# Decays, table loads, router transposes and attention's means moved between slots of a four-layer sequence kernel

## The chip, the cores and the metric

The kernel runs on one core of a Trainium2 chip. The metric is the device time of one launch in microseconds (us). Before the change three runs took 3055.7, 3059.55 and 3059.56 us: the median is 3059.55 us.

## What is computed

The input is x of shape (4, 1024, 128) in float32: 4 sequences, 1024 time steps, 128 features. Four stages follow one another, each with its residual and a layer norm:

```python
x = layernorm(x + mamba(x))     # 256 channels x 16 states, scanned over time
x = layernorm(x + moe16(x))     # 16 experts of 64, top 2, and a shared one of 352
x = layernorm(x + attention(x)) # LSTM of 20 units, then Gaussian weights
x = layernorm(x + moe4(x))      # 4 layers, each 4 experts of 512, top 2, exact GELU
```

The third stage matters here. An LSTM runs over time and gives for each step three non-negative weights w and a width sigma. A second recurrence gives the mean, `mu = w0 * mu_before + w1 / 1024 + w2 * (j + 1) / 1024`. Step j then takes the average of the earlier steps i with weights exp(-(i/(j+1) - mu)^2 / (2 sigma^2)), normalized, and the result is normalized over its features.

A layer of the fourth stage takes router logits, chooses two of four experts and turns the choice into a row of four weights per token (`comb`). Its experts are matmul, GELU, matmul; the four results are weighted with `comb` and added.

## The kernel before

**Tiling and periods.** Time is cut into 8 chunks of 128 steps; with the 4 sequences a tile is 128 features x 512 columns. The stages work on different chunks at once. In period i (0 to 8) the LSTM works on chunk i, attention and the four expert layers (`layer1_*`) on chunk i-1, the 16-expert layer (`layer0_*`) on chunk i+1, and the Mamba scan on chunk i+2. Ahead of period 0 an opening does the first two Mamba chunks. There is no LSTM in period 8, no `layer0` from period 7 on, and no Mamba scan from period 6 on.

**Slots.** A period is a list of slots, written by `period()`. Every engine has a program of its own, but all are made by the same slot loop; each stage is a generator, and a `yield` ends its part of a slot. An engine works strictly through its list, so the order inside a slot is the engine's order. In each slot comes first one LSTM step: TensorE `gates` (L907), ScalarE tanh (L917, L918), VectorE `keep`, `add_c`, `cell` (L931 to L937), ScalarE tanh of the cell (L921), VectorE `hist` (L942), which the next step's matmul reads. A period has 128 such steps, so 1024 in all. Then come the parts of `layer1`, `layer0`, the scan, and at last the decays ("burst").

**A layer of stage four** takes 23 slots (`LAYER`), counted o = 0 to 22. In o = 0 the mean (TensorE) is subtracted (VectorE, L372) and the router logits are made; in o = 1 ScalarE squares (L362); the variance matmuls (L347) stand in TensorE's o = 2; GpSimd's power, the broadcast of the reciprocal deviation (L354, o = 4) and `xhat` (L381, o = 4) follow. VectorE's choice of experts (L402 to L428) lies in o = 0, 1 and 3. In o = 4 TensorE transposes `comb1` into one half of `p_hid` (L646), ScalarE copies it out (L708), and then loads the table for GELU (L709). From o = 5 on there are 16 up-matmuls (v = 0 to 15, L658), 16 GELUs (L716) and, two slots later, 16 down-matmuls (L668). SyncE writes `combT1` to HBM in o = 5 (L1415) and loads it back, broadcast, in o = 6 (L1421); VectorE weights the experts (L822) from v = 6 on. In o = 20 ScalarE loads the table for Exp (L719), in the three first layers of the periods 1 to 5.

**Decays.** The Mamba scan needs exp(delta * a), an Exp on 128x508 on ScalarE (L1242), 32 per chunk. In the periods 1 to 5 they are made eight per layer: one in o = 22, two each in o = 0, 1, 2, one in o = 3. The scans (L1210) and products (L1219) on VectorE lie in o = 6 to 21; `layer0` advances in the other slots only.

**Attention.** Its first slots on VectorE: slot 0 `mw[0]` (L727), slot 1 `mw[1]` (L730), slot 2 the product with the steps (L734) and the saved mean (L738), slot 3 the addition (L741), slot 4 four scans of 128 columns (L745) and L750, slot 5 L753 and L756. Near its end one slot holds four `bn_stats` (L790), four `bn_aggr` (L795) and L798; GpSimd's power (L884) follows.

Of the kernel before, what the change touches and what calls it, by code (L numbers as in the profile page):

```python
# [10 lines left out]
P = 128  # L11
# [31 lines left out]
def body(nc, A, ctx, sem, out):  # L43
# [537 lines left out]
    def layer1_pe(q):  # L581
# [7 lines left out]
        for g in range(4):  # L589
            if g >= 2:  # L590
                pe.wait_ge(mup_taken, q * 4 + (g - 1))
            nc.tensor.matmul(p_hid[:, g % 2, :], w_mub[:, g, :], hist[:, q % 2, :, :], start=True, stop=True).then_inc(mup_done, 1)
            yield
# [36 lines left out]
        for l in range(L):  # L630
# [10 lines left out]
            for s_ in range(5):  # L641
                next(ln)
                if s_ == 4:
                    pe.wait_ge(g_comb, n + 1)
                    for j in range(B):
                        mm = nc.tensor.transpose(p_hid[0:E1, 1, j * P:(j + 1) * P], comb1[:, j, :], ident[:, :])  # L646
                    mm.then_inc(g_combT, 1)
                yield
            pe.wait_ge(n1.out_done, q * NL + l + 1)
            for v in range(UN + 2):  # L650
                if v < UN:
                    if v >= 2:
                        pe.wait_ge(g_gelu, n * UN + v - 1)
                    if v == 1:
                        pe.wait_ge(g_combT_taken, n + 1)
                    if v % FB == 0:
                        pe.wait_ge(w1_loaded[v // FB], 16 * (n + 1))
                    nc.tensor.matmul(p_hid[:, v % 2, :], w1[:, v // FB, (v % FB) * P:(v % FB + 1) * P], xhat[:, :],  # L658
                                     start=True, stop=True).then_inc(g_h, 1)
                if v >= 2:  # L660
# [12 lines left out]
    def layer1_act(q):  # L673
# [23 lines left out]
        for l in range(L):  # L697
            n = q * L + l
            ln = norm_act(n1, q * NL + l)
            for s_ in range(5):  # L700
# [3 lines left out]
                if s_ == 4:  # L704
                    act.wait_ge(g_combT, n + 1)
                    if n:
                        act.wait_ge(g_comb_stored, 16 * n)
                    nc.scalar.copy(combT1[:, :], p_hid[0:E1, 1, :]).then_inc(g_combT_taken, 1)  # L708
                    act.preload_act_table(ACT.Gelu)  # L709
                yield  # L710
            for v in range(UN + 2):
                if v < UN:
# [5 lines left out]
                    if v == UN - 1 and l < L - 1 and q + 3 < NCH:  # L718
                        act.preload_act_table(ACT.Exp)  # L719
# [3 lines left out]
    def layer1_dve(q):  # L723
# [10 lines left out]
        nc.vector.scalar_tensor_tensor(out=mdrive[:, :].rearrange("p (b t) -> p b t", b=B),  # L734
                                       in0=p_hid[:, 0, :].rearrange("p (b t) -> p b t", b=B), scalar=0.0,
# [7 lines left out]
        dve.wait_ge(m_step, q * 3 + 1)  # L743
        for j in range(B):
            mm = nc.vector.tensor_tensor_scan(mu[:, j, 1:CH + 1], tile(mw[:, 0, :], j), tile(mdrive, j), mu[:, j, 0:1],  # L745
                                              ALU.mult, ALU.add)
        mm.then_inc(mu_done, 1)
# [4 lines left out]
        dve.wait_ge(m_step, q * 3 + 2)  # L752
# [7 lines left out]
        dve.wait_ge(m_step, q * 3 + 3)  # L760
# [30 lines left out]
        mm.then_inc(st_done, 1)  # L791
        dve.wait_ge(st_done, q + 1)
# [6 lines left out]
        yield  # L799
# [55 lines left out]
    def layer1_pool(q):  # L855
# [24 lines left out]
        yield  # L880
        yield
        yield
        pool.wait_ge(vt_done, q + 1)
        nc.gpsimd.tensor_tensor(rstd_t[:, :], vtok[:, :], minus_half[:, :], ALU.pow).then_inc(rs_done, 1)  # L884
        for _ in range(4):
            yield
# [515 lines left out]
    def layer1_sp(q):  # L1402
# [52 lines left out]
    def period(i, of, soft):  # L1455
# [28 lines left out]
        while slot < total or (u < NCH and done["leave"] <= LEAVE) or (u + 1 < NCH and done["pre"] <= PRE) \  # L1484
                or (i == 0 and done["fold"] <= fold_slots):
            next(lstm, None)
            if layer1:
                next(layer1, None)
            o = (slot - att) % LAYER
# [10 lines left out]
            if u < NCH:  # L1500
# [73 lines left out]
    with nc.Block() as block:  # L1574
# [33 lines left out]
        def _(pe):  # L1608
            pe.wait_ge(prep_p, 12)

            def start():
                pe.wait_ge(loaded, 11 * 16)
                pe.wait_ge(loaded_w, 9 * 16)
                pe.wait_ge(prep_v, 3)
# [13 lines left out]
        def _(dve):  # L1628
# [10 lines left out]
            def start():  # L1639
# [4 lines left out]
                dve.wait_ge(prep_v, 2)  # L1644
# [81 lines left out]
```

## Time and profile before

| | |
|---|---|
| median of three runs | 3059.55 us |
| the profiled execution | 3062.91 us, its span 3061.1 us |
| TensorE busy | 2498.1 us, 82% |
| VectorE busy | 1894.9 us, 62% |
| ScalarE busy | 1388.8 us, 45% |
| GpSimd busy | 1010.2 us, 33% |
| mean granted TensorE clock | 0.834 |

In the profile PE is TensorE, DVE VectorE, ACT ScalarE, POOL GpSimd, SP SyncE. A busy share is a mean over stretches with different limits, so the timeline of single slots says more. The time between two `hist` (L942) is the length of a slot.

### The profile page before, as it was taken

Reading aid. Unit: us, or ns where it says so; the run is one execution under the profiler, and the core shown is the slowest. Engines: PE = TensorE matmul, PEld = TensorE weight load, DVE = VectorE, ACT = ScalarE, POOL = GpSimd, SP = SyncE. Lnnn points to the kernel's source line nnn. Section 1 sums busy time; section 2 is a strip of 40 time slices with the busy share of each in tenths; the row PEclk is TensorE's granted clock in tenths of the full one; section 3 lists DMA queues with packets and bytes.
Section 4 is the critical chain, followed back from the end, with each engine's and each line's share of the span. In section 5 each row is a group of like instructions: output and inputs, shape, how many; then the busy total and the mean of one; then the engine's idle time right before and its main releaser. Section 6 shows DMA issues by size and latency. Waiting matters only on the chain.

```text
span 3061.1 us, 31112 instructions
## 1 busy us (share of the span) xinstructions
PE 2498.1 (82%) x7376; PEld 1267.5 (41%) x7376; DVE 1894.9 (62%) x6569; ACT 1388.8 (45%) x4624; POOL 1010.2 (33%) x913
## 2 busy tenths in 40 slices
PE   5677864388887998689978989699978996899598
PEld 1233442254434444444435444444444444444444
DVE  5575785467766777577756776577765555444422
ACT  3323333345544554455545554455534444344233
POOL 4343463135432554244513543244520002000200
PEclk8797556579986999699977999699968996799599
DMA  3232331012320332023211321123201210111021
GB/s 121 84 87 73 111 100 39 0 61 97 94 63 28 96 100 63 29 85 100 90 39 51 100 80 59 30 80 97 90 14 58 69 59 14 42 60 59 11 83 59
DMA packets 111776, 204.74 MB, mean 67 GB/s; under 512 B 14799, under 2 KB 24422, under 8 KB 111592
## 3 DMA queue, kind: packets, MB, share of 16 engines
q1 hardware_dynamic: 111592, 202.75, 22.0%
q8 instruction: 59, 0.97, 0.1%
q14 instruction: 125, 1.02, 0.1%
HBM read 195.36 MB, written 7.34 MB: 66 GB/s over the span
## 4 chain that ended last, share of the span: by engine, by line
PE 40%; DVE 29%; ACT 16%; issue 8%; POOL 1%; DVEq 0%; POOLq 0%; ACTq 0%
PE p_hid L658 8%; PE p_turn L907 6%; DVE state L1210 6%; ACT cell_t L921 4%; PE p_misc L668 4%; DVE cell L937 3%; DVE add_c L934 3%; PE p_acc L668 3%; DVE weighed L1219 3%; DVE p_turn L931 2%; ACT decay L1242 2%; DVE hist L942 2%; ACT cand L918 2%; PE p_gate L465 2%; PE p_hid L957 1%
## 5 line engine op out<-in xcount | busy, mean ns | idle before, releaser
L907 PEld LDWEIGHTS p_turn<-hist,w_hh 22*128 22x128 f32 x2048 | 365.4, 221 | 1087.8 <-DVE hist L942 972.9
L907 PE MATMUL p_turn<-hist,w_hh 22*128 22x4 f32 x2048 | 451.1, 288 | 402.5 <-DVE hist L942 383.2
L658 PE MATMUL p_hid<-xhat,w 128*128 128x512 f32 x1024 | 574.1, 644 | 0.1
L921 ACT ACTIVATE cell_t<-cell 20x4 f32<-20x4 f32 x1024 | 207.7, 203 | 701.4 <-DVE cell L937 701.4
L1137 POOL TENSOR_TENSOR drive<-du,rows 128x512 f32<-128x512 f32 x256 | 456.1, 1782 | 66.4 <-DVE p_turn L1210 28.5
L931 DVE SCALAR_TENSOR_TENSOR p_turn<-p_turn,cell 20x4 f32<-20x4 f32 x1024 | 170.6, 167 | 478.5 <-ACT p_turn L917 455.3
L716 ACT ACTIVATE hid<-p_hid,b1f 128x512 f32<-128x512 f32 x512 | 351.9, 687 | 234.8 <-PE p_misc L668 146.0
L388 POOL TENSOR_TENSOR n_rstd<-n_var,minus_half 128x4 f32<-128x4 f32 x56 | 62.1, 1110 | 1090.5 <-DVE n_var L376 1090.5
L1156 POOL TENSOR_TENSOR y<-y,weighed 128x512 f32<-128x512 f32 x192 | 242.7, 1264 | 424.0 <-DVE weighed L1219 423.5
L942 DVE SCALAR_TENSOR_TENSOR hist<-p_turn,cell_t 20x4 f32<-20x4 f32 x1024 | 162.6, 159 | 275.7 <-ACT cell_t L921 275.7
L917 ACT ACTIVATE p_turn<-p_turn 96x4 f32<-96x4 f32 x1024 | 157.9, 154 | 355.3 <-PE p_turn L907 352.5
L1210 DVE TENSOR_TENSOR_SCAN state<-decay,drive 128x512 f32<-128x512 f32 x192 | 275.5, 1435 | 7.0 <-ACT decay L1242 1.1
L668 PE MATMUL p_acc<-hid,w 128*128 128x512 f32 x512 | 272.8, 616 | 0.0
L668 PE MATMUL p_misc<-hid,w 128*128 128x512 f32 x512 | 261.4, 592 | 0.0
L918 ACT ACTIVATE cand<-p_turn 32x4 f32<-32x4 f32 x1024 | 171.8, 168 | 24.9
L937 DVE SCALAR_TENSOR_TENSOR cell<-p_turn,add_c 20x4 f32<-20x4 f32 x1024 | 157.9, 154 | 35.3
L658 PEld LDWEIGHTS p_hid<-xhat,w 128*128 128x128 f32 x1024 | 159.2, 190 | 41.8 <-issue 26.9
L934 DVE SCALAR_TENSOR_TENSOR add_c<-p_turn,cand 20x4 f32<-20x4 f32 x1024 | 155.0, 151 | 31.6
L1219 DVE TENSOR_TENSOR weighed<-state,rows 128x512 f32<-128x512 f32 x208 | 147.5, 709 | 2.8 <-PE p_hid L1171 0.5
L668 PEld LDWEIGHTS p_misc<-hid,w 128*128 128x128 f32 x512 | 97.3, 190 | 122.5 <-issue 75.6
L668 PEld LDWEIGHTS p_acc<-hid,w 128*128 128x128 f32 x512 | 93.1, 191 | 98.0 <-issue 58.1
L1171 PE MATMUL p_hid<-weighed,ident 128*128 128x512 f32 x128 | 83.8, 748 | 59.1 <-DVE weighed L1219 58.8
(220 smaller groups left out, 3389.0 us busy)
## 6 DMA issues: line engine op xcount, KB each, us to landing
rows<-rows_dram SPq DMA_DIRECT2D x128, 512.0 KB, 5.1
w<-w_dram SPq DMA_DIRECT2D x128, 256.0 KB, 2.6
w<-in_w2T SPq DMA_DIRECT2D x128, 256.0 KB, 2.6
comb_b<-comb_dram SPq DMA_DIRECT2D x64, 512.0 KB, 4.6
rows<-comb_dram SPq DMA_DIRECT2D x128, 128.0 KB, 2.9
w<-in_w1T SPq DMA_DIRECT2D x16, 256.0 KB, 2.7
w_dram<-w SPq DMA_DIRECT2D x16, 256.0 KB, 2.2
out_xT<-result SPq DMA_DIRECT2D x8, 256.0 KB, 2.5
```

The source lines that it names most:

```text
L658: nc.tensor.matmul(p_hid[:, v % 2, :], w1[:, v // FB, (v % FB) * P:(v % FB + 1) * P], xhat[:, :], start=True, stop=True).then_inc(g_h, 1)
L668: nc.tensor.matmul((p_misc1, p_acc1)[e % 2][:, :], w2[:, e, f, :], hid1[:, w % 2, :], start=(f == 0), stop=(f == FB - 1)).then_inc(g_y, 1)
L716: nc.scalar.activation(hid1[:, v % 2, :], p_hid[:, v % 2, :], ACT.Gelu, bias=b1f[:, l * UN + v:l * UN + v + 1]).then_inc(g_gelu, 1)
L907: nc.tensor.matmul(gate_bank(i)[:, :, t:t + 1], w_hh[:, :], before, start=False, stop=False, skip_group_check=True).then_inc(gates_done, 1)
L918: nc.scalar.activation(cand[:, :], gate_bank(i)[96:128, :, t:t + 1].rearrange("p b o -> p (b o)"), ACT.Tanh)\
L921: nc.scalar.activation(cell_t[64:64 + PE_, :], cell[32:32 + PE_, :], ACT.Tanh, scale=0.5).then_inc(cell_tanh, 1)
L934: nc.vector.scalar_tensor_tensor(out=add_c[32:32 + PE_, :], in0=gate(0), scalar=1.0, in1=cand[0:PE_, :], op0=ALU.add, op1=ALU.mult).then_i ...
L937: nc.vector.scalar_tensor_tensor(out=cell[32:32 + PE_, :], in0=gate(32), scalar=0.5, in1=add_c[32:32 + PE_, :], op0=ALU.mult, op1=ALU.add) ...
L1137: nc.gpsimd.tensor_tensor(flat(drive[:, n % 2, :, :]), du[:, j, :], rows[:, (u * S + s_) % ROWS, 0, :], ALU.mult).then_inc(driven, 1)
L1156: nc.gpsimd.tensor_tensor(y[:, j, :], y[:, j, :], weighed[:, n % 2, :], ALU.add).then_inc(y_summed, 1)
L1210: nc.vector.tensor_tensor_scan(state_tile(u, k), flat(decay_tile(u, k)), flat(drive[:, n % 2, :, :]), 0.0, ALU.mult, ALU.add).then_inc(sca ...
L1219: nc.vector.tensor_tensor(weighed[:, n % 2, :], state_tile(u, k), rows[:, (u * S + s_) % ROWS, 1, :], ALU.mult).then_inc(weighed_done, 1)
```

## The change

1. **Decays first.** The decays of a slot are issued right behind the LSTM step, ahead of `layer1` and `layer0`.
2. **Table load for Exp** from o = 20 (behind the last GELU) to o = 21.
3. **Transposes of the choice** from o = 4 to o = 5, behind the first up-matmul, and into `p_acc1`; the copy from o = 4 to o = 6, behind the second GELU; the wait for the copy from v = 1 to the first down-matmul into `p_acc1` (v = 6). SyncE's store and its broadcast loads come a slot later. The table load for GELU stays in o = 4.
4. **Attention's means.** 1/T is multiplied into the weights once. TensorE makes the projections in the order 0, 2, 1, 3; the addition is joined to the max (one operation on 128x512 fewer per chunk), and the four scans lie in two slots.
5. **Statistics.** `bn_aggr` and the addition of epsilon come a slot behind `bn_stats`; GpSimd's power follows a slot later.

```diff
@@ mamba/attention means: TensorE @@
-        for g in range(4):
-            if g >= 2:
-                pe.wait_ge(mup_taken, q * 4 + (g - 1))
-            nc.tensor.matmul(p_hid[:, g % 2, :], w_mub[:, g, :], ...
+        for k, g in enumerate((0, 2, 1, 3)):
+            if k >= 2:
+                pe.wait_ge(mup_taken, q * 4 + (k - 1))
+            nc.tensor.matmul(p_hid[:, k % 2, :], w_mub[:, g, :], ...
@@ layer1_pe @@
-                if s_ == 4:
-                    pe.wait_ge(g_comb, n + 1)
-                    for j in range(B):
-                        mm = nc.tensor.transpose(p_hid[0:E1, 1, j * P:(j + 1) * P], comb1[:, j, :], ident[:, :])
-                    mm.then_inc(g_combT, 1)
...
-                    if v == 1:
-                        pe.wait_ge(g_combT_taken, n + 1)
...
+                if v == 0:
+                    pe.wait_ge(g_comb, n + 1)
+                    for j in range(B):
+                        mm = nc.tensor.transpose(tile(p_acc1, j)[0:E1, :], comb1[:, j, :], ident[:, :])
+                    mm.then_inc(g_combT, 1)
...
+                    if f == 0 and e == 1:
+                        pe.wait_ge(g_combT_taken, n + 1)
@@ layer1_act @@
                 if s_ == 4:
-                    act.wait_ge(g_combT, n + 1)
-                    if n:
-                        act.wait_ge(g_comb_stored, 16 * n)
-                    nc.scalar.copy(combT1[:, :], p_hid[0:E1, 1, :]).then_inc(g_combT_taken, 1)
                     act.preload_act_table(ACT.Gelu)
...
-                    if v == UN - 1 and l < L - 1 and q + 3 < NCH:
-                        act.preload_act_table(ACT.Exp)
+                if v == 1:
+                    act.wait_ge(g_combT, n + 1)
+                    if n:
+                        act.wait_ge(g_comb_stored, 16 * n)
+                    nc.scalar.copy(combT1[:, :], p_acc1[0:E1, :]).then_inc(g_combT_taken, 1)
+                if v == UN and l < L - 1 and q + 3 < NCH:
+                    act.preload_act_table(ACT.Exp)
@@ layer1_dve @@
-        nc.vector.tensor_scalar(mw[:, 1, :], p_hid[:, 1, :], 0.0, 1.0 / T, ALU.max, ALU.mult).then_inc(mup_taken, 1)
-        yield
-        dve.wait_ge(mup_done, q * 4 + 3)
         dve.wait_ge(steps_loaded[q % 2], 16 * (q // 2 + 1))
         nc.vector.scalar_tensor_tensor(out=mdrive..., in0=p_hid[:, 1, :]..., in1=steps..., op0=ALU.max, op1=ALU.mult)
         nc.vector.tensor_copy(mu[:, :, 0:1], mu[:, :, CH:CH + 1]).then_inc(mup_taken, 1)
         yield
+        dve.wait_ge(mup_done, q * 4 + 3)
+        dve.wait_ge(mup_taken, q * 4 + 2)
+        nc.vector.scalar_tensor_tensor(out=mdrive[:, :], in0=p_hid[:, 0, :], scalar=0.0, in1=mdrive[:, :],
+                                       op0=ALU.max, op1=ALU.add).then_inc(mup_taken, 1)
+        yield
         dve.wait_ge(mup_taken, q * 4 + 4)
-        nc.vector.tensor_tensor(mdrive[:, :], mdrive[:, :], mw[:, 1, :], ALU.add).then_inc(m_step, 1)
-        yield
-        for j in range(B):  (four scans)
+        mu_scan((0, 1))
+        yield
+        mu_scan((2, 3)).then_inc(mu_done, 1)
...
         mm.then_inc(st_done, 1)
+        yield
         dve.wait_ge(st_done, q + 1)
...
         nc.vector.tensor_scalar(vtok[:, :], mv..., EPS, None, ALU.add).then_inc(vt_done, 1)
         yield
-        yield
@@ layer1_sp @@
-                if w == 0:
+                if w == 1:
                     sp.wait_ge(g_combT_taken, n + 1)
                     sp.dma_start(comb1_dram[n % 2], combT1[:, :]).then_inc(g_comb_stored, 16)
-                if w == 1:
+                if w == 2:
                     sp.wait_ge(g_comb_stored, 16 * (n + 1))
@@ period @@
             next(lstm, None)
+            o = (slot - att) % LAYER
+            if u < NCH and layer1 and att - 1 <= slot < tail - 2:
+                for _ in range({22: 1, 0: 2, 1: 2, 2: 2, 3: 1}.get(o, 0)):
+                    next(burst, None)
             if layer1:
                 next(layer1, None)
-            o = (slot - att) % LAYER
...
-                if layer1 and att - 1 <= slot < tail - 2:
-                    for _ in range({22: 1, 0: 2, 1: 2, 2: 2, 3: 1}.get(o, 0)):
-                        next(burst, None)
@@ preparation, VectorE @@
+                nc.vector.tensor_scalar(w_mu[:, 1:2], w_mu[:, 1:2], 1.0 / T, None, ALU.mult).then_inc(prep_v, 1)
```

## Rows read from the trace of the kernel before

**Rows 1.** The page: busy time, granted clock in 40 slices, the chain by engine.

```profile
PE 2498.1 (82%) x7376; PEld 1267.5 (41%) x7376; DVE 1894.9 (62%) x6569; ACT 1388.8 (45%) x4624; POOL 1010.2 (33%) x913
...
PEclk8797556579986999699977999699968996799599
...
PE 40%; DVE 29%; ACT 16%; issue 8%; POOL 1%; DVEq 0%; POOLq 0%; ACTq 0%
```

**Rows 2.** Groups by line: shapes, count | busy us, mean ns | idle before, releaser.

```profile
L719 ACT ACT_TABLE_LOAD x15 | 19.2, 1283 | 0.3
...
L708 ACT COPY combT<-p_hid 4x512 f32<-4x512 f32 x32 | 18.4, 575 | 24.8 <-PE p_hid L646 24.2
...
L646 PE MATMUL p_hid<-ident,comb 128*4 128x128 f32 x128 | 21.8, 299 | 0.0
...
L741 DVE TENSOR_TENSOR mdrive<-mdrive,mw 128x512 f32<-128x512 f32 x8 | 5.5, 692 | 0.3
...
L745 DVE TENSOR_TENSOR_SCAN mu<-mw,mu,mdrive 128x128 f32<-128x128 f32 x32 | 14.0, 500 | 0.3
...
L795 DVE BATCH_NORM_AGGREGATE mv<-stats 128x2 f32<-128x6 f32 x32 | 3.0, 156 | 0.3
```

**Rows 3.** Timeline (start, length in us): o = 20 and 21 with the Exp table load.

```profile
1422.19 0.16 DVE L942 SCALAR_TENSOR_TENSOR hist<-p_turn,cell_t 20x4 f32<-20x4 f32 x1 [0.27 <-ACT cell_t L921]
...
1423.12 1.28 ACT L719 ACT_TABLE_LOAD   x1
...
1425.51 0.16 DVE L942 SCALAR_TENSOR_TENSOR hist<-p_turn,cell_t 20x4 f32<-20x4 f32 x1 [0.27 <-ACT cell_t L921]
...
1427.27 0.17 DVE L931 SCALAR_TENSOR_TENSOR p_turn<-p_turn,cell 20x4 f32<-20x4 f32 x1
```

**Rows 4.** Timeline: o = 20 of the next layer, which has no load.

```profile
1537.68 0.16 DVE L942 SCALAR_TENSOR_TENSOR hist<-p_turn,cell_t 20x4 f32<-20x4 f32 x1 [0.27 <-ACT cell_t L921]
...
1540.11 0.16 DVE L942 SCALAR_TENSOR_TENSOR hist<-p_turn,cell_t 20x4 f32<-20x4 f32 x1 [0.27 <-ACT cell_t L921]
```

**Rows 5.** Timeline: o = 0 and 1 of a layer whose o = 0 has `silu`.

```profile
1373.85 0.60 ACT L517 ACTIVATE silu<-p_gate 128x512 f32<-128x512 f32 x1 [1.22 <-PE p_gate L465]
1374.47 1.33 ACT L1242 ACTIVATE decay<-delta,a_neg 128x508 f32<-128x508 f32 x2
...
1375.70 0.15 ACT L917 ACTIVATE p_turn<-p_turn 96x4 f32<-96x4 f32 x1
...
1376.68 0.63 ACT L362 ACTIVATE esig<-mdrive 128x512 f32<-128x512 f32 x1
...
1377.22 1.31 ACT L1242 ACTIVATE decay<-delta,a_neg 128x508 f32<-128x508 f32 x2
1377.37 0.97 PEld L347 LDWEIGHTS p_acc<-mean_w,esig 128*128 128x128 f32 x8 [0.17 <-ACT esig L362]
```

**Rows 6.** Stretches o = 2 to 5: length, busy PE, PEld, DVE, ACT, POOL, clock, DMA.

```profile
1434.20:1445.10 10.90, 9.66 (x43) 5.64 (x43) 7.53 (x38) 8.46 (x23) 2.96 (x3) 1.00 0.02 3
1492.10:1503.40 11.30, 9.64 (x42) 5.58 (x42) 7.35 (x37) 8.87 (x24) 2.46 (x3) 1.00 0.02 4
1376.90:1387.30 10.40, 9.64 (x42) 5.62 (x42) 7.44 (x38) 8.45 (x23) 2.46 (x3) 1.00 0.08 25
```

**Rows 7.** Timeline: o = 4 in period 3, ScalarE behind its copy.

```profile
1442.58 1.28 ACT L709 ACT_TABLE_LOAD   x1
...
1443.88 0.15 ACT L917 ACTIVATE p_turn<-p_turn 96x4 f32<-96x4 f32 x1
```

**Rows 8.** Timeline: o = 4 in period 7.

```profile
2792.33 0.58 ACT L708 COPY combT<-p_hid 4x512 f32<-4x512 f32 x1 [1.90 <-PE p_hid L646]
```

**Rows 9.** Stretches of whole layers, period 3 and period 4 (columns as in Rows 6).

```profile
1369.50:1428.10 58.60, 52.75 (x163) 24.56 (x162) 44.85 (x148) 32.62 (x110) 30.40 (x26) 1.00 0.33 99
...
1703.60:1764.20 60.60, 55.43 (x164) 25.79 (x163) 44.96 (x148) 33.03 (x110) 30.79 (x26) 0.95 0.34 96
```

**Rows 10.** The page: DMA issues, size and median time to landing.

```profile
comb_b<-comb_dram SPq DMA_DIRECT2D x64, 512.0 KB, 4.6
```

More of the change, by code:

```diff
@@ L588, in layer1_pe @@
         pe.wait_ge(xm_done, min(q + 3, NCH))
-        for g in range(4):
-            if g >= 2:
-                pe.wait_ge(mup_taken, q * 4 + (g - 1))
-            nc.tensor.matmul(p_hid[:, g % 2, :], w_mub[:, g, :], hist[:, q % 2, :, :], start=True, stop=True).then_inc(mup_done, 1)
+        for k, g in enumerate((0, 2, 1, 3)):
+            if k >= 2:
+                pe.wait_ge(mup_taken, q * 4 + (k - 1))
+            nc.tensor.matmul(p_hid[:, k % 2, :], w_mub[:, g, :], hist[:, q % 2, :, :], start=True, stop=True).then_inc(mup_done, 1)
             yield
@@ L729, in layer1_dve @@
         dve.wait_ge(mup_done, q * 4 + 2)
-        nc.vector.tensor_scalar(mw[:, 1, :], p_hid[:, 1, :], 0.0, 1.0 / T, ALU.max, ALU.mult).then_inc(mup_taken, 1)
-        yield
-        dve.wait_ge(mup_done, q * 4 + 3)
         dve.wait_ge(steps_loaded[q % 2], 16 * (q // 2 + 1))
         nc.vector.scalar_tensor_tensor(out=mdrive[:, :].rearrange("p (b t) -> p b t", b=B),
-                                       in0=p_hid[:, 0, :].rearrange("p (b t) -> p b t", b=B), scalar=0.0,
+                                       in0=p_hid[:, 1, :].rearrange("p (b t) -> p b t", b=B), scalar=0.0,
                                        in1=steps[:, q % 2, 0:1, :].to_broadcast([P, B, CH]),
@@ L739, in layer1_dve, with mu_scan @@
         yield
-        dve.wait_ge(mup_taken, q * 4 + 4)
-        nc.vector.tensor_tensor(mdrive[:, :], mdrive[:, :], mw[:, 1, :], ALU.add).then_inc(m_step, 1)
-        yield
[L743 to L747, printed above, removed]
+        dve.wait_ge(mup_done, q * 4 + 3)
[3 more added lines that the diff above has]
+        yield
+        dve.wait_ge(mup_taken, q * 4 + 4)
+        def mu_scan(js):
+            for j in js:
+                mm = nc.vector.tensor_tensor_scan(mu[:, j, 1:CH + 1], tile(mw[:, 0, :], j), tile(mdrive, j), mu[:, j, 0:1],
+                                                  ALU.mult, ALU.add)
+            return mm
+        mu_scan((0, 1))
+        yield
+        mu_scan((2, 3)).then_inc(mu_done, 1)
         dve.wait_ge(esig_done, q + 1)
@@ L751, in layer1_dve @@
         yield
-        dve.wait_ge(m_step, q * 3 + 2)
+        dve.wait_ge(m_step, q * 2 + 1)
         nc.vector.tensor_tensor(at_a[:, :].rearrange("p (b t) -> p b t", b=B), mw[:, 1, :].rearrange("p (b t) -> p b t", b=B),
@@ L759, in layer1_dve @@
         dve.wait_ge(ab_done, q + 1)
-        dve.wait_ge(m_step, q * 3 + 3)
+        dve.wait_ge(m_step, q * 2 + 2)
         for i in range(q + 3):
@@ L879, in layer1_pool @@
         nc.gpsimd.tensor_tensor(rnorm[:, :], ss[:, :], minus_half[:, :], ALU.pow).then_inc(rn_done, 1)
-        yield
-        yield
-        yield
+        for _ in range(4):
+            yield
         pool.wait_ge(vt_done, q + 1)
         nc.gpsimd.tensor_tensor(rstd_t[:, :], vtok[:, :], minus_half[:, :], ALU.pow).then_inc(rs_done, 1)
-        for _ in range(4):
+        for _ in range(3):
             yield
@@ L1613, in start @@
                 pe.wait_ge(loaded_w, 9 * 16)
-                pe.wait_ge(prep_v, 3)
+                pe.wait_ge(prep_v, 4)
             of = dict(pre=mamba_pre_pe, scan=mamba_scan_pe, leave=mamba_leave_pe, fold=fold_pe, layer0=layer0_pe, layer1=layer1_pe, lstm=lstm_pe, fill=fill_pe)
@@ L1644, in start @@
                 dve.wait_ge(prep_v, 2)
+                nc.vector.tensor_scalar(w_mu[:, 1:2], w_mu[:, 1:2], 1.0 / T, None, ALU.mult).then_inc(prep_v, 1)
+                dve.wait_ge(prep_v, 3)
                 nc.vector.tensor_copy(w_mub[:, :, :], w_mu[:, :].rearrange("p (n o) -> p n o", o=1).to_broadcast([PE_ + 2, 4, P]))\
```

## The prediction

> **What bounds the kernel now.** I read the page first [rows 1]. No engine is full: TensorE is busy for 82% of the span, and the chain that ended last goes 40% over TensorE, 29% over VectorE and 16% over ScalarE, with every engine in turn. The chain hops like this because of the LSTM: 1024 steps, each through TensorE, ScalarE, VectorE, ScalarE, VectorE, with the rest of the work between them in a fixed order. So the unit of account is the slot, from one `hist` to the next, and a slot ends late for the engine whose other work stands longest in front of its next LSTM instruction. The timeline shows which: in o = 20 of a layer with a table load the slot takes 1425.51 - 1422.19 = 3.32 us, and the load alone is 1.28 of it [rows 3]; the same slot of the layer without a load takes 2.43 us [rows 4]. The groups by line give sizes and counts [rows 2], the stretches tell how much room TensorE has [rows 6]. A removed operation is worth something only in a slot that its engine ends.
>
> **The change, part by part.**
>
> *The Exp table load, from o = 20 to 21.* It runs 15 times [rows 2]. In o = 20 it stands behind a GELU and ends the slot: 3.32 - 2.43 = 0.89 us each [rows 3, 4]. In o = 21 there is no GELU. VectorE has an addition and a product there, and its next `keep` starts at 1427.27, 1.6 us after `hist` ended at 1425.67 [rows 3]. ScalarE's last LSTM operation releases `hist`, so it is free at 1425.51, and a load of 1.28 ends at 1426.8; with the tanh of 0.15 [rows 5] `keep` could start at 1427.0, ahead of 1427.27. VectorE covers the load with 0.3 us to spare. Gain 15 x 0.89 = 13.4 us. Bounds: 13.4 with full cover; none if the load costs as much in the new slot.
>
> By the Trainium skill, "ScalarE: Activation LUTs", section "What ACT_TABLE_LOAD costs", each switch also pays a drain, about 2.66 us in all; the load moved to o = 21 would then end 1.1 us past the cover and eat the gain. The trace speaks against it: from the start of a load to the start of the tanh right behind it are 1443.88 - 1442.58 = 1.30 us [rows 7].
>
> *Attention's means.* One operation of 0.69 us per chunk goes, 8 x 0.69 = 5.5 us [rows 2]. The four scans (14.0 / 8 = 1.75 us) stand with two other operations in slot 4; half of them, 0.87, moves to slot 3, where 0.69 is freed. Slot 3 gets 0.2 longer, slot 4 0.9 shorter: 0.7 per chunk if VectorE ends both. VectorE is 62% busy over all [rows 1], but in slot 4 it has these scans and two wide operations, so I take the whole 5.5 (bounds: 0 if TensorE ends them at its low clock, 7.0 where slot 3 is ended by ScalarE anyway). The new order of the projections costs nothing: every consumer still stands one slot behind its matmul. The added 1/T multiply is one small operation before period 0. *Statistics:* `bn_aggr` (3.0 / 8 = 0.38) with an addition leaves a slot that VectorE ends for one with room: 0.3 us per chunk, 2.5 in all (bounds 0 and 4.5). GpSimd's power has one slot less before its reader, over 1 us, about what it needs; if it is late the 2.5 is gone. Together 8 us.
>
> *Decays first, and the transposes, at a layer's start.* These must be taken together. In 20 layer starts (periods 1 to 5) the decays now stand ahead of `silu` and of the square.
> (a) Where o = 0 holds a `silu` (about one layer in three, as `layer0` goes through its units in steps of three slots and makes seven per layer), ScalarE waits 1.22 us for `p_gate`, then does silu, then two decays, and the tanh starts at 1375.70 behind them [rows 5]. With the decays in the wait, the tanh follows silu: 1.2 us gained.
> (b) In o = 1 the square now stands behind two decays, 1.31 us [rows 5]. For ScalarE the sum of the slot is the same. But TensorE's variance matmuls wait for the square (they start 0.06 after it [rows 5]), and behind them stand `layer0`'s matmuls, a filler and the LSTM's own `gates`. TensorE's program now stops 1.3 us longer.
> (c) In o = 4 the copy (0.57 [rows 2]) leaves the front of the table load; there the load directly precedes the tanh, 1442.58 to 1443.88 [rows 7]. But the transposes (21.8 / 32 = 0.68 us per layer [rows 2]) stay on TensorE, a slot later.
> What comes out is what TensorE allows from the variance matmuls to the first heavy slot: its work there is unchanged, and its idle time is 10.90 - 9.66 = 1.24, 11.30 - 9.64 = 1.66 and 10.40 - 9.64 = 0.76 us in the three positions of `layer0` [rows 6]. The start moves by 1.31: +0.1, -0.35 and +0.55 us; the third is the one with silu in o = 0 and gains 1.2 there, so -0.65. Over 20 layer starts, 7 x 0.1 - 7 x 0.35 - 6 x 0.65 = -5.7 us. Bounds: 20 x -0.57 = -11.4 less 6 x 1.2, about -19, if TensorE's wait is harmless; 20 x 1.31 = +26 if all of it comes through.
> The copy in o = 6 (0.57) lies beside a scan on VectorE in periods 1 to 5. SyncE's load is now issued in o = 7 and lands in 4.6 us [rows 10]; its first reader stands in o = 11, four slots of 58.60 / 23 = 2.55 us [rows 9] or 10 us later. Even with a slot for the store ahead of it, it is covered. If that cover went, VectorE would hold the LSTM for what is missing.
>
> *Periods 6 to 8.* No decays, so only (c). In period 7 TensorE is late in o = 4: the copy waits 1.90 us for the transposes before it runs 0.58 [rows 8]; all that leaves the path to the table load, and TensorE then pays for the transposes a slot later: bounds 0 and 2.5 us per layer, taken 1.0. Period 6 has TensorE full again behind it: 0.2. In period 8 nothing covers the chain transposes, copy, load, first GELU: 0.57 and 0.68 leave it, I take 0.9 per layer (bounds 0 and 1.3). 4 x (1.0 + 0.2 + 0.9) = 8.4 us; with part of it lost to refills, 8.
>
> **The sum.** 13.4 + 8 + 5.7 + 8 = 35 us. The profiled execution took 3062.9 us (span 3061.1 and 1.8 around it), so 3027.8; it stands 3.4 us above the median, hence 3024.5 us.
>
> **The rivals.**
> *TensorE's clock falls at the layer starts (slower than before).* One mechanism: the square behind two decays leaves TensorE waiting 1.3 us more in o = 1, and the clock goes to 1.2 GHz there. The trace knows such falls: of two layers of the same work the one at a mean clock of 0.95 took 60.60 us, the one at 1.00 took 58.60 [rows 9]. If all 20 layer starts pay the 1.31 (26 us, in place of the 5.7 gained) and the 13 or so that are free of it now pay 2.0 each (26 us), the other 29.4 of gain are outweighed: -29.4 + 52 = +23, 3082 us. It decides once a layer start costs more than 29.4 / 20 = 1.5 us. For it: the low clock stands in many slices of [rows 1]. Against: the longest wait of TensorE at a layer's end, in o = 20, goes with the load.
> The Trainium skill, "TensorE: Matmul & The Clock Gate", section "Part 1: The HAM clock gate (the "warmup" mystery)", says an idle TensorE drops to 1.2 GHz and a busy one regains 2.4; both levels stand in [rows 9] as 0.95 and 1.00 of means, and which way this change tips it no row shows.
> *The clock falls vanish.* With o = 20 shorter, TensorE is busier before each boundary; I count about 7 such falls at the layer starts, of which one stands in [rows 9], at 2.0 us each: 14 us more gain, 3010 us.
> *The load costs the same in o = 21.* Then 13.4 is lost: 3038 us. Against: the 0.3 us of cover.
> *TensorE takes everything but the load back.* The gains of attention and the layer starts end in its queue, since it leads the chain with 40% [rows 1], and the load keeps half: 35 - 29 = 6 us, 3054 us: it is the case nearest to no change.
>
> **How the numbers follow.** The forecast has 0.53, own range 3013 to 3034 (the bounds of the three middle terms, not all at one end); falls vanish 0.17; load not covered 0.13; taken back 0.06; clock falls 0.11. For 8 in 10 the range goes from 3004 to 3044: it takes in most of the vanishing case and the uncovered load, and leaves out the last two and a little below. A measurement of this kernel tells 0.2% (6 us) from no change. Faster by more: 0.53 + 0.17 + 0.13 and a part of the fourth, 0.85; slower by more: 0.1; the rest, 0.05, within 0.2%.
>
> **What would show it.** Right: o = 20 at 2.4 us in all layers and o = 21 still at 2.3 to 2.6; the wait of silu ahead of the decays gone; the variance matmuls 1.3 us later behind the cell's tanh, and a first heavy slot that starts no more than 0.6 us later against o = 1; slot 4 of attention 0.9 us shorter. Wrong: low clock in layers of periods 1, 3 and 6 where it now reads 1.00; a tanh behind the Exp load that its `keep` waits for; VectorE waiting for `comb_b`; a total above 3044 or below 3004.

## The result and the profile after

In 15 runs the changed kernel took 3047.8 us (median; 3037.7 to 3061.9), beside 3058.6 us before (3052.5 to 3069.7): ratio 0.9965, interval 0.9953 to 0.9976. It is faster by 10.8 us, 0.35%. The forecast was 3024.5 us, a gain of 35, with a range up to 3044. The profiled execution took 3049.6 us, its span is 3047.8.

The page of the changed kernel, against [rows 1]:

```profile
PE 2512.8 (82%) x7376; PEld 1272.4 (42%) x7376; DVE 1891.7 (62%) x6562; ACT 1384.6 (45%) x4624; POOL 1014.8 (33%) x913
...
PEclk8797556579995999689987999699968996898589
...
PE 41%; DVE 32%; ACT 12%; issue 8%; POOL 1%; DVEq 0%; POOLq 0%; ACTq 0%
```

ScalarE's share of the chain fell from 16% to 12%: its stalls in front of the LSTM went, as meant. But TensorE is busy for 2512.8 us in place of 2498.1 with the same 7376 matmuls. More busy time for the same work means a lower clock. The mean granted clock says so too: 0.829 against 0.834.

The timeline of o = 20 and 21 of a layer (start, length), the answer to [rows 3]:

```profile
1421.39 0.16 DVE L947 SCALAR_TENSOR_TENSOR hist<-p_turn,cell_t 20x4 f32<-20x4 f32 x1 [0.27 <-ACT cell_t L926]
...
1423.79 1.28 ACT L720 ACT_TABLE_LOAD   x1
1423.81 0.16 DVE L947 SCALAR_TENSOR_TENSOR hist<-p_turn,cell_t 20x4 f32<-20x4 f32 x1 [0.27 <-ACT cell_t L926]
...
1425.09 0.15 ACT L922 ACTIVATE p_turn<-p_turn 96x4 f32<-96x4 f32 x1
...
1425.32 0.17 DVE L936 SCALAR_TENSOR_TENSOR p_turn<-p_turn,cell 20x4 f32<-20x4 f32 x1
...
1426.13 0.16 DVE L947 SCALAR_TENSOR_TENSOR hist<-p_turn,cell_t 20x4 f32<-20x4 f32 x1 [0.27 <-ACT cell_t L926]
```

The slot without the load (o = 20) now takes 1423.81 - 1421.39 = 2.42 us, where it took 3.32. The load begins with the next `hist`, the tanh follows it 1.30 us later, and o = 21 takes 1426.13 - 1423.81 = 2.32 us with the load in it. All 15 pairs of slots are alike: o = 20 fell from 3.32 to 2.42 us, and o = 21 is 2.32 us after the change and was 2.32 or 2.33 in 14 of the 15 before.

The timeline of a layer start (o = 1 and 2) in period 1:

```profile
765.84 0.61 ACT L362 ACTIVATE esig<-mdrive 128x512 f32<-128x512 f32 x1
766.51 0.97 PEld L347 LDWEIGHTS p_acc<-mean_w,esig 128*128 128x128 f32 x8 [1.21 <-ACT esig L362]
766.51 1.05 PE L347 MATMUL p_acc<-mean_w,esig 128*128 128x1 f32 x8 [1.12 <-ACT esig L362]
```

The new wait is where it was expected: TensorE stands still for 1.12 us until ScalarE has squared, since two decays came first.

Whole stretches (length; busy PE, PEld, DVE, ACT, POOL; granted clock; DMA). First before: the last three layers of periods 1 and 3, period 7 from its first layer on, and period 8 from the last LSTM step to the end:

```profile
701.10:874.00 172.90, 157.66 (x487) 73.70 (x486) 134.34 (x443) 96.71 (x324) 89.19 (x74) 1.00 0.30 92
1369.50:1542.40 172.90, 157.61 (x486) 73.81 (x486) 134.32 (x442) 96.73 (x325) 89.26 (x74) 1.00 0.29 90
2617.50:2831.90 214.40, 203.32 (x592) 97.61 (x590) 94.39 (x496) 97.47 (x358) 4.03 (x4) 0.92 0.18 57
2854.90:3061.10 206.20, 171.47 (x486) 89.10 (x486) 57.10 (x173) 67.95 (x100) 25.77 (x22) 0.83 0.17 53
```

Then the same stretches of the changed kernel:

```profile
699.30:874.00 174.70, 161.81 (x488) 74.52 (x487) 135.31 (x442) 96.36 (x324) 89.38 (x74) 0.97 0.29 91
1368.10:1541.80 173.70, 161.75 (x488) 74.96 (x486) 134.41 (x442) 96.43 (x325) 90.05 (x74) 0.97 0.30 90
2599.70:2811.50 211.80, 205.28 (x592) 97.82 (x590) 94.39 (x495) 97.02 (x357) 4.03 (x4) 0.90 0.18 58
2834.50:3047.80 213.30, 176.43 (x486) 92.46 (x486) 56.51 (x172) 67.47 (x100) 25.75 (x22) 0.80 0.16 51
```

Two losses stand in these rows. Layers that ran at a clock of 1.00 now run at 0.97, and although two slots of 0.9 us got shorter in them they take 1.8 and 0.8 us longer. And period 8, which should have gained, takes 7.1 us more at 0.80 in place of 0.83. The LSTM itself ended 20.4 us earlier (2834.5 against 2854.9); period 8 gave 7.1 of that back.

The 15 runs of the changed kernel say how much the clock matters: the fastest, 3037.7 us, had a mean clock of 0.834, the slowest, 3061.9, one of 0.824, and the line through all is -2160 us per unit of clock (correlation -0.94). Below, "at equal clock" is the mean time brought to 0.836 with 2200 us per unit. It is an estimate. The slope through the runs of single kernels lay between 900 and 3300; where a kernel's clock lies 0.007 from its before's (e4, e8, e9), the ends of that range would move its value in the last column by 8 to 9 us.

### The profile page after: what moved, and what is told of

It is laid out like the page before. It is cut to its first block, busy times and chain, and to the rows that moved or that the text cites. A ratio compares the mean times of both kernels' runs of the same rounds, so it can differ in the third digit from the quotient of the medians.

```text
span 3047.8 us, 31113 instructions
## 1 busy us (share of the span) xinstructions
PE 2512.8 (82%) x7376; PEld 1272.4 (42%) x7376; DVE 1891.7 (62%) x6562; ACT 1384.6 (45%) x4624; POOL 1014.8 (33%) x913
## 4 chain that ended last, share of the span: by engine, by line
PE 41%; DVE 32%; ACT 12%; issue 8%; POOL 1%; DVEq 0%; POOLq 0%; ACTq 0%
PE p_hid L651 9%; DVE state L1215 7%; PE p_turn L912 6%; ACT cell_t L926 4%; PE p_misc L668 4%; DVE cell L942 3%; DVE add_c L939 3%; DVE weighed L1224 3%; PE p_acc L668 3%; DVE p_turn L936 2%; DVE terms L828 2%; PE p_gate L465 2%; DVE hist L947 2%; PE p_hid L962 2%; PE p_up L469 1%
## 5 line engine op out<-in xcount | busy, mean ns | idle before, releaser
L651 PE MATMUL p_hid<-xhat,w 128*128 128x512 f32 x1024 | 580.9, 650 | 8.0 <-DVE xhat L381 7.2
```

## The experiments

They were run in four groups, on three chips (e1 to e4 and e10 to e13 on one, e5 to e9 on another, e14 to e17 on the third). In each the kernel before ran beside them; its means were 3060.1 us (23 runs, clock 0.8366), 3066.8 (27, 0.8336), 3068.7 (23, 0.8328) and 3057.4 (9, 0.8372). At equal clock these are 3061.4, 3061.5, 3061.6 and 3060.1: nearly all that differs between the groups is clock. All numbers below are means.

| run | us | clock | against before | ratio, 95% interval | at equal clock |
|---|---|---|---|---|---|
| e1 decays | 3061.1 | 0.8351 | +1.0 | 1.0003, 0.9992 to 1.0014 | -2 |
| e2 Exp load | 3047.8 | 0.8346 | -12.3 | 0.9962, 0.9947 to 0.9976 | -17 |
| e3 transposes | 3063.6 | 0.8323 | +3.5 | 1.0013, 1.0004 to 1.0023 | -6 |
| e4 attention | 3072.2 | 0.8297 | +12.1 | 1.0046, 1.0028 to 1.0064 | -3 |
| e5 changed, decays late | 3044.2 | 0.8325 | -22.6 | 0.9929, 0.9909 to 0.9950 | -25 |
| e6 changed, square first | 3038.0 | 0.8317 | -28.8 | 0.9913, 0.9883 to 0.9943 | -33 |
| e8 changed, fillers | 3061.4 | 0.8263 | -5.4 | 0.9984, 0.9968 to 1.0001 | -21 |
| e9 before, fillers | 3052.3 | 0.8411 | -14.5 | 0.9956, 0.9939 to 0.9973 | +2 |
| e10 changed again | 3052.1 | 0.8277 | -16.6 | 0.9949, 0.9926 to 0.9971 | -28 |
| e11 square first, fillers | 3032.2 | 0.8352 | -36.5 | 0.9876, 0.9854 to 0.9898 | -31 |
| e12 decays late, fillers | 3044.8 | 0.8345 | -23.9 | 0.9917, 0.9896 to 0.9938 | -20 |
| e13 attention, fillers | 3066.7 | 0.8347 | -2.0 | 0.9986, 0.9973 to 0.9999 | +2 |
| e14 as e11, transposes late only to period 6 | 3033.8 | 0.8364 | -23.6 | 0.9924, 0.9912 to 0.9936 | -25 |
| e15 as e11, transposes back | 3030.6 | 0.8396 | -26.8 | 0.9913, 0.9900 to 0.9927 | -22 |
| e16 as e15, attention as before | 3032.1 | 0.8396 | -25.3 | 0.9918, 0.9906 to 0.9931 | -20 |
| e17 as e14, fillers in period 8 | 3029.4 | 0.8406 | -28.0 | 0.9909, 0.9896 to 0.9923 | -21 |

### Each part alone

e1 is the kernel before with this edit:

```diff
             next(lstm, None)
+            o = (slot - att) % LAYER
+            if u < NCH and layer1 and att - 1 <= slot < tail - 2:
+                for _ in range({22: 1, 0: 2, 1: 2, 2: 2, 3: 1}.get(o, 0)):
+                    next(burst, None)
             if layer1:
                 next(layer1, None)
...
-                if layer1 and att - 1 <= slot < tail - 2:
-                    (the burst)
```

> Kernel of before with the decays first alone. Theory A (the clock): of the changed kernel's 15 runs the time falls with the mean granted clock, and its profiled run has low clock in every layer start of the periods 1 and 3, where before had none. The decays ahead of the square let TensorE wait in o = 1 and so cost clock: this part alone is slower or no faster, 0 to +15 us, with a lower mean clock than before (0.834) and low clock in layers of periods 1 and 3. Theory B (sizes): the clock is chance, the part is worth the -5.7 us of the prediction less what o = 3 gained (+0.4 us x 20 = 8): about +2, mean clock as before, no new falls.

e2:

```diff
-                    if v == UN - 1 and l < L - 1 and q + 3 < NCH:
-                        act.preload_act_table(ACT.Exp)
+                if v == UN and l < L - 1 and q + 3 < NCH:
+                    act.preload_act_table(ACT.Exp)
```

> Kernel of before with the Exp table load moved alone. Both theories: 15 x 0.89 = 13.4 us faster, o = 20 at 2.42 in all layers and o = 21 unchanged. Theory A adds: TensorE waits less, so the mean clock is not below 0.834 and the gain is 13 to 20 us. If the load costs as much in its new slot: no change.

e3 holds point 3 of the change as the front's diff shows it (`layer1_pe`, `layer1_act`, `layer1_sp`), and nothing else.

> Kernel of before with the transposes, the copy and SyncE's steps moved alone. In the changed kernel o = 4 is 0.58 us shorter and o = 5 0.5 us longer in periods 1 to 5. Theory B (sizes): the part only moves work from slot to slot, -3 to +3 us in all, and the 8.4 us I put on periods 6 to 8 are not there. Theory A: the square is not delayed here, so TensorE has its 1.2 us of room and keeps the 0.5: -8 to -15 us, with the clock of before.

e4 holds points 4 and 5.

> Kernel of before with attention's means and statistics alone. Both theories: 6 to 9 us faster (one operation of 0.69 us per chunk, and 0.3 to 0.6 for bn_aggr), o-slots of the layers unchanged, clock within 0.002 of 0.834. If the slots are ended by TensorE at its low clock: under 3 us.

Only the Exp load paid, 12.3 us where 13.4 were forecast. The decays alone gave nothing, and the theory that their wait costs clock did not come out of e1. TensorE does wait there for the square (27.4 us in 24 waits of its matmuls, against 3.8 us in 4 before), and the slot behind that wait, from the `hist` of o = 2 to that of o = 3, takes 3.02 us in the mean of the 20 layers, against 2.68 before; o = 0 gains 0.55 us in return. But e1's mean clock is only 0.0015 lower, and low clock did not come to the layers of period 1, as expected. The transposes cost 3.5 us, outside what either theory gave, and attention's part 12.1, a part that removes eight operations and adds only one small one. By their time the parts add up to +4.3 us; the changed kernel has -11. At equal clock they are -2, -17, -6 and -3, together -28, and the changed kernel stands at -28 to -30 by the same reckoning (3031.9 from the 15 runs, -28 in e10). So at equal clock the whole change is worth 5 to 7 us less than the 35 of the sum, with larger misses of both signs in the parts (attention 5 us and decays with transposes 6 under, the Exp load 4 over). What the parts do to TensorE's clock was not in the sum, and it does not add up: alone they lowered it by 0.0015, 0.0020, 0.0043 and 0.0069, together by 0.005 (e10).

The stretches of e4, the last three layers of periods 1 and 3, show where its loss sits, in layers that its edit does not touch:

```profile
699.50:877.20 177.70, 161.93 (x489) 75.08 (x487) 135.23 (x443) 96.70 (x324) 88.54 (x74) 0.98 0.31 90
1373.60:1554.00 180.40, 166.55 (x488) 77.76 (x486) 134.51 (x442) 96.65 (x324) 89.11 (x74) 0.95 0.29 87
```

They took 172.9 us each before, at 1.00.

### The square and the decays

e5 puts all decays back behind `layer0` and the scan (e1's diff reversed, in the changed kernel). e6 puts the square alone back ahead of its two decays:

```diff
-            if u < NCH and layer1 and att - 1 <= slot < tail - 2:
-                (the burst)
+            decay_now = u < NCH and layer1 and att - 1 <= slot < tail - 2
+            if decay_now and o != 1:
+                decay_burst()
             if layer1:
                 next(layer1, None)
+            if decay_now and o == 1:
+                decay_burst()
```

> The changed kernel with the decays back at the end of the slot. At one mean clock (0.836, slope 2200 us per unit of clock from the 15 runs of the changed kernel) the parts were worth -2 (decays), -17 (Exp load), -6 (transposes), -3 us (attention), together -28; the changed kernel stands at -29 by the same reckoning. Theory A (each part is worth its own, the clock takes back): without the decays first this kernel is at -26 at equal clock, and its time is 3060.4 - 26 + 2200 x (0.836 - its clock). Theory B (the parts work against each other in the slots): at equal clock it is better than the changed kernel by 5 us or more.

> The changed kernel with the decays of o = 1 behind the square again, and ahead of layer1 elsewhere. Theory A, in its form 'the wait of TensorE for the square costs the clock': the five layer starts that turn slow in o = 2 no longer do, the mean clock is 0.002 to 0.004 above the changed kernel's and the time 6 to 12 us below its. If the falls have another cause (the end of the layer before, o = 20 to 22): within 3 us of the changed kernel.

e10 is the changed kernel unchanged, beside the kernel before in a later group.

> The changed kernel once more, beside the kernel before and the three others of this group on one chip, so that clocks are compared there. Theory A: the decays ahead of the square cost clock; this kernel then has a mean clock at least 0.004 under the kernel before's, and 10 us or more above the kernel with the square first (it was 3036.7 beside a before of 3068.8). At equal clock it stands 29 us under before again. If the clock differs from chip to chip only: same clock as before, 29 us faster.

With the square first the kernel is 12 us faster against its group's before than the changed kernel in e10 (-28.8 against -16.6), with a clock 0.002 under before's where the changed kernel is 0.005 under. The two stand in different groups and e6 has six runs (3030 to 3056 us), so the 12 us are good to some 10, and at equal clock 5 of them are left. e5 lies between (-22.6). The falls of the clock, seen in the timelines as pairs of 128x512 matmuls that take up to 2.1 us in place of 1.1, stood at 15 and 17 of the 21 later layer starts (layers 2 to 4 of periods 1 to 7) in the two profiles of the changed kernel, at 10 in the kernel before, at 8 in e5 and at 6 in e6. In periods 1 to 5 the falls that begin in o = 2 fit the square: 5 and 9 in the changed kernel, none in e6. Yet e1, which has the same wait, has 8 slow layer starts, none of those of periods 1 to 5 in o = 2, and e2 and e9 have one and two such falls without the wait. The wait makes the clock fall only together with something else in the change; with what was not tested. The same stretches of periods 1 and 3 in e6:

```profile
696.60:867.20 170.60, 157.69 (x487) 73.45 (x486) 135.09 (x443) 96.43 (x325) 89.56 (x74) 1.00 0.31 93
1358.80:1529.70 170.90, 159.09 (x487) 73.94 (x486) 134.40 (x442) 96.38 (x325) 90.14 (x74) 0.99 0.30 91
```

They are 2.3 and 2.0 us shorter than before and 4.1 and 2.8 us shorter than in the changed kernel.

### Fillers

TensorE has free time in o = 21 and 22. e8 (changed kernel) and e9 (kernel before) put one more filler matmul of 256 columns into each, in the periods with an LSTM:

```diff
             if fill and layer1 and att <= slot < tail and 1 <= o <= 3 and slot < CH and i < NCH:
                 fill(CT >> wide)
+            if fill and layer1 and att <= slot < tail and o in (21, 22) and slot < CH and i < NCH:
+                fill(CT // 2, 0)
```

> The changed kernel with one filler matmul of 256 columns more in o = 21 and in o = 22 of every layer of periods 1 to 7 (it writes an unused half of a bank). Most slow layer starts, before and after, turn slow in o = 22. If TensorE's low activity at a layer's end is the cause, the mean clock rises by 0.005 or more and the time falls by 8 to 17 us against the changed kernel, to 3031 to 3040. If the falls come from elsewhere, the fillers cost 0 to 10 us (27 of them where TensorE is not free, 0.5 us each) and the clock stays.

> The kernel of before with the same fillers. Theory A: it gains less than the changed kernel does from them, since fewer of its layer starts are slow (10 of 21 against 15): 5 to 12 us faster than before, and e8 against e9 shows the change's own worth, -24 to -29 us. If the fillers do nothing: as before, and e8 against e9 is the -11 of the result.

The fillers made the kernel before 14.5 us faster, by nothing but clock (0.8411 against 0.8336; at equal clock they cost 2). Its slow layer starts fell from 10 to 5. That is more than the 5 to 12 us expected of e9. The changed kernel they did not help, and with them it is 9 us slower than the kernel before with them: 17 slow layer starts, and all of them now begin in o = 2, 3 or 5, most of them behind the wait for the square, where in the changed kernel many began in o = 22. My expectation for e8 missed: the cause I had named fits the kernel before, and is at most one of two in the changed one. e11 takes both away (e6 and the fillers), e12 the decays altogether (e5 and the fillers), e13 tests attention's part on the filled kernel before:

> The changed kernel, square ahead of the decays in o = 1, and the fillers in o = 21 and 22. In the changed kernel the fillers moved the slow layer starts from o = 22 to o = 2 and 3, where TensorE waits for the square. If that wait is what is left, both together leave few slow layer starts (under 6 of 21), a mean clock 0.005 or more above the kernel before's, and the time is 3020 to 3030, the best of all. If the falls only wander with any edit: clock as before, 3030 to 3045.

> The changed kernel with all decays at the end of the slot, and the fillers. At equal clock it was 25 us under before; with the clock of the filled kernel before (+0.007) 3023 to 3035, some 5 us behind the kernel with the square first (which gains in o = 0). If falls wander: 3040 to 3050.

> The kernel of before with attention's part and the fillers. Attention's part alone was 12 us slower, at a mean clock 0.007 lower. If that is the clock at the layers' ends, the fillers cure it: it then is 0 to 6 us faster than the filled kernel before (3052 beside 3067, so 14.5 us under before), that is 14 to 21 us under before. If attention's part has a cost of its own, it stays 8 us or more above the filled kernel before.

e11, 3032.2 us, is 20 us below the changed kernel of its group; 3 of 21 layer starts are slow, all in periods 6 and 7. That is the pattern of two places in the changed kernel, the layer's end and the wait for the square: with the end filled alone 17 starts are slow (e8), with the square first alone 6 (e6), with both 3. That the wait alone does it is not shown, since e1 has it without these falls. Of the clock expected it brought half (+0.0024 on before), and it ended 2 us above its range. e12 missed its range by 10 us, although only two layer starts were slow: its clock was 0.8345, and at equal clock it is 5 us behind e5, no more than that estimate can be off. In e13 the second of the two cases came true: attention's part costs the filled kernel before 12 us too (-2.0 against -14.5), so the layers' ends are not where it loses.

### Attention, the transposes and period 8

e14 is e11 with the transposes, the copy and SyncE's steps at their old place when q >= 6 (periods 7 and 8). e15 has them at the old place always. e16 is e15 without attention's part. e17 is e14 with:

```diff
-            if fill and layer1 and att <= slot < tail and 1 <= o <= 3 and slot < CH and i < NCH:
+            if fill and layer1 and att <= slot < tail and 1 <= o <= 3 and (slot < CH or i == NCH):
                 fill(CT >> wide)
```

> Changed kernel, square ahead of the decays in o = 1, fillers in o = 21 and 22, and in periods 7 and 8 the transposes, copy and SyncE's steps at their old place. If the place is the cause of period 8's +7 us: period 8 at 206 to 207 us, and the time 7 to 14 us under the kernel that has them moved everywhere (3032.7 beside a before of 3069.5), about 40 under before. If the clock of period 8 is tied to something else: period 8 stays at 213, time within 4 us.

> As the last, with the transposes at their old place in all periods. The move shortens o = 4 by 0.58 and lengthens o = 5 by 0.5 in periods 1 to 5: if that is its whole worth there, this kernel is within 3 us of the last. If the move gives TensorE room that the clock repays (theory A), it is 5 us or more slower than the last.

> The kernel of before with two parts alone: decays first (square ahead of them in o = 1) and the Exp load moved, and the fillers; it is the last kernel without attention's part. If attention's part costs 12 us through the clock of the first layers (as with fillers on the kernel before), this is 8 to 14 us faster than the last, and the best kernel needs no change of attention. If that loss was the chance of one place of the layers, this is 3 to 8 us slower than the last.

> As e14, and the filler matmuls of o = 1 to 3 also in period 8, where no LSTM keeps TensorE busy. If the low clock (74 to 88 us of period 8) comes from TensorE's waits in the layer starts, period 8 gets 4 to 10 us shorter, and low clock there falls below 50 us. If the waits are too short to matter or the fillers stand in the way: +1 to +4 us (12 fillers of 0.5 to 1 us in front of the norm's matmuls).

Period 8 in e11, e14 and e17 (from the last LSTM step to the end), one fence each:

```profile
2824.30:3037.60 213.30, 175.91 (x486) 91.49 (x486) 56.70 (x172) 67.58 (x101) 25.77 (x22) 0.80 0.16 51
```

```profile
2829.80:3035.30 205.50, 171.49 (x486) 89.16 (x486) 56.50 (x172) 67.95 (x100) 25.75 (x22) 0.83 0.17 53
```

```profile
2823.60:3027.90 204.30, 174.79 (x510) 88.32 (x510) 56.50 (x172) 67.51 (x100) 25.76 (x22) 0.88 0.17 53
```

The place of the transposes decides period 8: 213.3 us with the new place (e11), 205.5 with the old (e14). In all profiles with the new place period 8 took 212.8 to 213.8 us, in all without it 204.3 to 207.8. Most of the loss sits behind the layer starts: the four rows of 16 GELUs take 109.2 us together in the changed kernel, against 103.5 before. VectorE's wait for a `comb_b` load, seen once in period 8 of the changed kernel, is not the cause, since e11 has no such wait and the same 213 us. The 24 filler matmuls of e17 lift the clock of the period from 0.83 to 0.88 and take only 1.2 us off it (204.3), where 4 to 10 were expected. One layer start of period 8 shows the difference, first in the changed kernel, then in the kernel before (the norm's last matmuls, the table load, the copy):

```profile
2922.06 1.28 ACT L705 ACT_TABLE_LOAD   x1
...
2923.88 2.08 PE L354 MATMUL p_misc<-ident,n_rstd 128*128 128x128 f32 x8 [1.34 <-POOL n_rstd L388]
2925.99 0.69 DVE L381 TENSOR_TENSOR xhat<-mdrive,p_misc 128x512 f32<-128x512 f32 x1 [2.89 <-PE p_misc L354]
...
2926.74 2.07 PE L651 MATMUL p_hid<-xhat,w 128*128 128x512 f32 x2 [0.78 <-DVE xhat L381]
...
2928.85 0.69 ACT L712 ACTIVATE hid<-p_hid,b1f 128x512 f32<-128x512 f32 x1 [5.50 <-PE p_hid L651]
```

```profile
2942.68 1.16 PE L354 MATMUL p_misc<-ident,n_rstd 128*128 128x128 f32 x8 [1.34 <-POOL n_rstd L388]
...
2943.88 0.69 DVE L381 TENSOR_TENSOR xhat<-mdrive,p_misc 128x512 f32<-128x512 f32 x1 [1.97 <-PE p_misc L354]
...
2945.24 1.28 ACT L709 ACT_TABLE_LOAD   x1
2946.73 0.69 ACT L716 ACTIVATE hid<-p_hid,b1f 128x512 f32<-128x512 f32 x1 [0.21 <-PE p_hid L658]
```

The load did leave the path: it now runs during the norm. But the same eight matmuls take 2.08 us in place of 1.16, the first up-matmul 2.07, and the first GELU starts 4.97 us behind the norm's matmuls (2923.88 to 2928.85) in place of 4.05. The transposes and the copy left the chain, and it became slower. Why the new place makes the clock fall earlier there is open.

For the whole kernel e14 did not gain the 7.8 us that its period 8 did. It took 3033.8 us where e11 took 3032.2, in different groups; against the before of its own group it stands at -23.6, e11 at -36.5, and some 40 were expected. In its profile period 7 took 220.4 us from the first layer on where e11 took 215.1. Whether the rest is the group or the edit these runs don't tell. In e15 the transposes are back everywhere, and it is 3.2 us faster than e14, which is less than five runs each can tell (some 4 us): no worth of moving them shows in this kernel.

e15 against e16 is attention's part once more: 3030.6 and 3032.1 us, no difference that can be told. Neither expected case came true (8 to 14 us faster without the part, or 3 to 8 slower). Their profiles show what its gain meets. Stretches of period 3: attention, then the first layer; e16, without the part, then e15, with it:

```profile
1253.00:1302.10 49.10, 39.00 (x119) 25.64 (x120) 35.19 (x143) 17.58 (x71) 14.99 (x15) 0.53 0.04 15
1302.10:1358.90 56.80, 52.64 (x164) 24.76 (x163) 43.52 (x145) 32.91 (x108) 30.20 (x25) 1.00 0.30 89
```

```profile
1249.40:1298.10 48.70, 39.29 (x119) 25.95 (x120) 34.55 (x143) 17.61 (x72) 14.99 (x15) 0.54 0.04 15
1298.10:1358.50 60.40, 57.54 (x165) 27.10 (x164) 43.53 (x146) 33.00 (x109) 30.25 (x25) 0.91 0.27 83
```

Attention is 0.4 us shorter with the part, and the layer behind it 3.6 us longer, at a clock of 0.91 in place of 1.00. Over the periods 1 to 7 attention got 10.5 us shorter in e15 (0.4 to 2.9 each), and the first layers of periods 1, 3 and 5 together 9.9 us longer. That the shorter attention causes the longer slow stretch behind it was seen in these two profiles, and in e4, but not tested by itself; where the 12 us of e4 and e13 come from beyond it stays open.

## Why the prediction was wrong

Its sum took TensorE's clock as given, and gave a fall of the clock at the layer starts 0.11 as a rival with its own price. It came true in part, besides the gains, and not in place of them; its own sign, low clock in layers of periods 1 and 3, appeared. That is the step that failed: the sum put the clock at nothing, and it belongs there as a term of each edit, since here a thousandth of mean clock is worth 2 us. In the group of e10, TensorE spent 1026 us of the kernel before at the low clock (2 x (1 - 0.8328) x 3068.7) and 1052 of the changed one. At equal clock the change is worth 28 to 30 us of the 35 forecast; by the same estimate the clock took back 11 us in that group and some 18 in the 15 runs, and the terms of the sum were some 6 too large. The rule of the Trainium skill, "TensorE: Matmul & The Clock Gate", section "Part 1: The HAM clock gate (the "warmup" mystery)", that an idle TensorE falls to 1.2 GHz, agrees with e9, where filler matmuls raised the mean clock from 0.8336 to 0.8411, and with e11, where they and the earlier square raised the changed kernel's from 0.8277 to 0.8352. The wait of e1 alone, at 0.8351 beside 0.8366, moved it little. The prediction cited the rule and let it change nothing.

**The Exp load** was right in mechanism and size: 12.3 us alone (0.9962, 0.9947 to 0.9976) against 13.4, o = 20 at 2.42 us, o = 21 unchanged. The drain that the Trainium skill, "ScalarE: Activation LUTs", section "What ACT_TABLE_LOAD costs", adds to a load did not show: the tanh started 1.30 us after the load did. The cover was luck in part. The 0.3 us to spare were read from the one o = 21 of 15 that took 2.57 us; in the slot shown above the tanh ends at 1425.24 and `keep` starts at 1425.32, so 0.08 us were to spare.

**Attention, 8 us,** was wrong in sign by time: +12.1 alone, -3 at equal clock, nothing in e15. The operations went and the slots became shorter; I never asked what follows a stretch that already runs at half clock.

**Decays and transposes at the layer starts, 5.7 us.** (a) and (c) happened as traced; in the changed kernel o = 4 got shorter and o = 5, which has the transposes, longer, by the same half microsecond. What (c) gains it therefore pays back. (b) was seen too, 1.12 us of TensorE's wait. In the sum two of three layer positions were to absorb it or nearly so; e1 shows 0.34 us more per layer behind it, and the decays alone gave +1.0 us, not a gain. In the changed kernel it had a second price, the clock, which the sum left out: -28.8 us with the square first against -16.6, good to some 10, of which 5 are left at equal clock.

**Periods 6 to 8, 8 us.** Period 7 gained 2.6 us in the profile (4 forecast). Period 8 lost 7.1 where I had put a gain of 3.6: there the step was wrong that a shorter chain of waits is a shorter time. Here nothing else than these matmuls keeps TensorE busy.

**The cover of `comb_b`** held beside the LSTM; in period 8 VectorE waited once for the load, without a price that e11 would show.

**The rival of vanishing falls** rested on the shorter o = 20. e2 fits it in its profile (6 slow layer starts against 10), but its mean clock was 0.002 below before's: not confirmed.

The lowest times are those of e17, 3029.4 us (0.9909, 0.9896 to 0.9923), and e15, 3030.6; the lowest ratio to the before of its group is e11's (0.9876, 0.9854 to 0.9898). Which kernel is best, the groups don't settle. e16, which takes from the change only the Exp load and the decays ahead of everything but the square, and adds fillers at the layers' ends, can't be told from e15 and e17 and has none of the other parts.

## What to carry to other kernels

Where TensorE waits often and shortly, read its busy time and mean granted clock beside the span: more busy time with the same count of matmuls is clock lost, and it can eat a correctly counted gain. Spare work of another engine in front of an operation that TensorE waits for can cost time though that engine's own sum stays the same: here the next slot grew from 2.68 to 3.02 us. Judge such edits over many runs and together with their clock, and test parts in combination, as their effects on the clock don't add.

## What the runs showed of the hardware

- One kernel's runs spread over 24 us (3037.7 to 3061.9) and its mean clock over 0.824 to 0.834, correlated at -0.94. The kernel before had 3057 to 3069 us as its means in four groups, and 3060.1 to 3061.6 at equal clock; the two groups on the same chip had 3060.1 and 3068.7.
- Useless matmuls made a kernel 14.5 us faster (e9: 0.9956, 0.9939 to 0.9973).
- A table load right ahead of a tanh took 1.28 us, and the tanh started 1.30 us after the load did; in o = 21 the load lengthened none of the 15 slots (2.32 us).
- Two filler matmuls per layer helped the kernel before (clock +0.0075) and not the changed one (0.8263 with them in e8, 0.8277 without in e10).
